# Row stores and accumulator and residual loads of the attention issued on ScalarE's queue

### What does this kernel compute?

```python
def _L0_attn_ref(x, gamma):
    energy = jnp.einsum('bit,bjt->bij', x, x)
    energy_new = jnp.max(energy, axis=-1, keepdims=True) - energy
    attention = jax.nn.softmax(energy_new, axis=-1)
    out = jnp.einsum('bij,bjt->bit', attention, x)
    return gamma * out + x
...
x = x + _layernorm(_L0_attn_ref(_layernorm(x, axis=-1), L0_attn_gamma), axis=-1)
x = x + _layernorm(_L0_ffn_ref(_layernorm(x, axis=-1), L0_ffn_weight, L0_ffn_bias, L0_ffn_lora_A, L0_ffn_lora_B, L0_ffn_lora_start_indices), axis=-1)
```

### What was edited?

`load_acc`, `load_res` and `store_x1` leave SyncE's program and stand in ScalarE's, with the same waits. Within a strip they move as well: the store and the accumulator load from slot 4 to slot 5, the residual load of strip m from its slot 6 to slot 1 of the next strip, and the normalisation of the next accumulator from slot 6 to slot 0 of the next strip, behind that slot's operand copy. The residual load of the last strip follows its `norm_att`.

```diff
@@ SyncE, in the strips
-                load_acc(b, 0)
...
-                        if s == 4:
-                            if m:
-                                store_x1(b, m - 1)
-                            if m + 1 < NP:
-                                load_acc(b, m + 1)
-                        if s == 6:
-                            load_res(b, m)
...
                 for i in range(NT):
-                    if i == 2:
-                        store_x1(b, NP - 1)
@@ ScalarE
+            def load_acc(b, m):
+                if m < 2:
+                    act.wait_ge(rl_done, 3 * (b * NP + NP - 1 + m))
+                else:
+                    act.wait_ge(x1_done, b * NT + 2 * (m - 1))
+                act.dma_start(acc[:, m % 2, :, :], x_pairs[b * NP + m]).then_inc(acc_dma[m % 2], DMA)
+
+            def load_res(b, m):
+                if m:
+                    act.wait_ge(x1_dma, DMA * (b * NP + m))
+                else:
+                    wait_energies(act, b, NE - 1)
+                act.dma_start(x_res[:, :, :], x_pairs[b * NP + m]).then_inc(res_dma, DMA)
+
+            def store_x1(b, m):
+                act.wait_ge(x1_done, b * NT + 2 * m + 2)
+                act.dma_start(x1d[b * NP + m], x_res[:, :, :]).then_inc(x1_dma, DMA)
...
-                        if m == 0 and s == 1:
-                            norm_acc(b, 0)
+                        if m == 0 and s == 0:
+                            load_acc(b, 0)
+                        if s == (0 if m else 1):
+                            norm_acc(b, m)
+                        if s == 1 and m:
+                            load_res(b, m - 1)
...
-                        if s == 6 and m + 1 < NP:
-                            norm_acc(b, m + 1)
+                        if s == 5:
+                            if m:
+                                store_x1(b, m - 1)
+                            if m + 1 < NP:
+                                load_acc(b, m + 1)
...
                     else:
                         norm_att(b, NP - 1)
+                        load_res(b, NP - 1)
+                    if i == 2:
+                        store_x1(b, NP - 1)
```

### Where does the old version spend its time?

One profiled execution on the slowest core, in us unless ns is written; L12 is line 12 of the kernel. 1 busy time (PEld: TensorE's weight loads), 2 busy tenths in 40 slices (PEclk: granted clock), 3 DMA queues, 4 the chain that ended last, 5 costly groups with the idle time before them and its releaser, 6 DMA issues. The chain is left out here.

```text
span 1488.0 us, 17349 instructions
## 1 busy us (share of the span) xinstructions
PE 1340.4 (90%) x6320; PEld 622.9 (42%) x6320; DVE 854.5 (57%) x1247; ACT 543.2 (37%) x528; POOL 783.4 (53%) x670
## 2 busy tenths in 40 slices
PE   4899987889998987999999988889989999889997
PEld 2344443344444433444454534434444443334443
DVE  5454656766765446577633255678766554654552
ACT  4413244343344332445420232534333443233331
POOL 5426456256666552677650355655555565444543
PEclk9999998999999999999999998989999999989998
DMA  7986635455566799899659574343566787986542
GB/s 186 215 213 234 198 102 163 128 165 154 163 181 163 184 215 241 236 221 235 168 121 206 186 238 150 102 144 101 152 182 193 204 220 180 229 207 151 148 128 71
DMA packets 385333, 263.30 MB, mean 177 GB/s; under 512 B 310976, under 2 KB 343488, under 8 KB 382944
## 3 DMA queue, kind: packets, MB, share of 16 engines
q1 hardware_dynamic: 366112, 237.81, 61.9%
q10 hardware_dynamic: 19136, 24.38, 5.1%
HBM read 127.40 MB, written 59.77 MB: 126 GB/s over the span
## 5 line engine op out<-in xcount | busy, mean ns | idle before, releaser
L541 PE MATMUL ring<-region,rings 128*128 128x512 f16 x1920 | 431.1, 384 | 26.9 <-DMA rings<-rings 22.1
L541 PE MATMUL ring<-xh,rings 128*128 128x512 f16 x1536 | 356.8, 391 | 45.5 <-DMA rings<-rings 37.3
L541 PE MATMUL ring<-region 128*128 128x512 f16 (+3 forms) x1920 | 372.8, 357 | 26.3 <-DMA region<-xh 26.2
L541 PEld LDWEIGHTS ring<-region,rings 128*128 128x128 f16 x1920 | 189.0, 99 | 261.7 <-issue 32.7
L541 PEld LDWEIGHTS ring<-region 128*128 128x128 f16 x1920 | 185.2, 101 | 209.3 <-issue 35.9
L541 PEld LDWEIGHTS ring<-xh,rings 128*128 128x128 f16 x1536 | 153.0, 101 | 234.4 <-issue 59.4
L810 DVE TENSOR_TENSOR rings<-temps,rings 128x1024 f16<-128x1024 f32 x80 | 150.8, 1886 | 81.8 <-ACT rings L1054 81.8
L541 PE MATMUL ring<-even,rings 128*128 128x512 f16 x768 | 175.9, 387 | 11.3 <-DVE xio L841 11.3
L841 DVE SCALAR_TENSOR_TENSOR xio<-ring,coef,xio 128x512 f32<-128x512 f32 x164 | 118.0, 746 | 88.8 <-PE ring L541 85.5
L1181 POOL TENSOR_SCALAR veps<-mv 128x1 f32<-128x1 f32 x128 | 55.0, 430 | 209.4 <-DVE mv L691 207.4
L1054 ACT ACTIVATE rings<-temps 128x1024 f16<-128x1024 f32 x80 | 83.8, 1051 | 140.6 <-POOL temps L1245 87.6
(11 more groups left out here) (100 smaller groups left out, 1246.0 us busy)
## 6 DMA issues: line engine op xcount, KB each, us to landing
xio<-in_L_attn_x SPq DMA_DIRECT2D x48, 1024.0 KB, 6.0
xio<-in_L_attn_x SPq DMA_DIRECT2D x32, 512.0 KB, 4.6
x_rows<-xio SPq DMA_DIRECT2D x16, 1024.0 KB, 6.0
region<-x_rows SPq DMA_DIRECT2D x32, 512.0 KB, 4.7
out_x<-region SPq DMA_DIRECT2D x32, 512.0 KB, 5.4
energies<-xio SPq DMA_DIRECT2D x56, 256.0 KB, 3.8
rings<-in_L_ffn_weight SPq DMA_DIRECT2D x16, 512.0 KB, 5.6
weights<-rings SPq DMA_DIRECT2D x16, 512.0 KB, 6.6
```

The costliest lines, as they stand in the source:

```text
L541: mm = nc.tensor.matmul(ps, lhs[u], rhs[v], start=first and n == 0, stop=last and n == 2, skip_group_check=onto)
```

### How long did it take before?

| | before |
|---|---|
| median of 3 runs | 1486.68 us (1478.9 to 1486.74) |
| profiled execution: time / span | 1489.81 us / 1488.0 us |
| mean granted clock of TensorE | 0.962 |
| TensorE busy | 1340.4 us, 90% |
| VectorE / ScalarE / GpSimd busy | 854.5 / 543.2 / 783.4 us |
| SyncE's DMA queue (q1) | 237.81 MB, 61.9% of 16 engines |
| ScalarE's DMA queue (q10) | 24.38 MB, 5.1% of 16 engines |

### What happened to the run time?

Run time went up by 3.1%.

| | before | after |
|---|---|---|
| median of 4 runs | 1485.94 us (1478.9 to 1486.74) | 1529.76 us (1526.55 to 1534.43) |
| ratio | 1 | 1.0308, 95% interval 1.0267 to 1.035 |
| span of the profiled execution | 1488.0 us | 1532.6 us |
| mean granted clock of TensorE | 0.962 | 0.950 |
| TensorE busy | 1340.4 us | 1350.2 us |

The account below looks back on a forecast made before the run. The prediction took TensorE, busy 90% of the span, to bound the attention, its gaps being transpose waits. A third of a ceiling of some 62 us, about 21 us, gave 1486.7 - 21 = 1466 us, range 1442 to 1490.

Parts of the forecast that it names:

- The change lets the transposes start without standing behind these 2 MB in one queue.: Strip borders: transposes no longer queue behind store and accumulator load; at one border TensorE idled 3.31 us, plus 1.45 us slowdown.
- The normalisation's wait of 5.94 us in the chain that feeds TensorE: ScalarE at a strip border: moving the accumulator normalisation behind one more operand copy takes this 5.94 us wait out.
- Issue cost on ScalarE: Three added DMA issues per strip on ScalarE, well under 1 us each, on an engine 37% busy.
- A third of a ceiling of 62 us: Attention: 48.0 us of transpose waits plus about 1.45 us for each of perhaps ten slowed products; about 21 us gained.
- The way to the other side: Strip borders: alternating packets, loads behind strip loads, longer ScalarE waits; 1 us more at 14 borders, about 1500 us; slower 0.14.

### Why was the prediction wrong?

The forecast was 1466 us, 20 us less than before; measured were 1529.76 us, 43.8 us more. The main cause: the row store and the accumulator load, 2 MB together, are now issued about 1 us ahead of a transpose that has less time to spare (4.0 us) than the one they delayed before (5.7 us): that of the left operand of the strip's last product, slot 6. At the strip border read from the trace, SyncE's program had issued that transpose first; it landed in 3.5 us and TensorE did not wait. Now it takes 10.1 us where 4.0 us are left. In nine of the 16 strips TensorE stands 5.2 to 7.0 us for it, 57.5 us in all, where the same nine products had waited 13.6 us before: 44 us more, about the size of the whole loss. The kernel before with nothing changed but this order, all of it still on SyncE's queue, took 1535.61 us, 1.0369 times its time, so the order alone is enough for the whole loss. With the two transfers put back in SyncE's program behind that transpose, and the rest of the change kept, the kernel took 1476.05 us (0.9979). Holding the pair back until that transpose had landed brought the changed kernel to 1501.52 us (1.0141), about half the way.

- *"The change lets the transposes start without standing behind these 2 MB in one queue."* This step failed. Having a queue to itself did not spare the transpose: it took 10.1 us with the pair (store and accumulator load) issued 1 us ahead of it in another queue, and 8.9 us with the pair 0.9 us ahead of it in its own. The Trainium skill, "DMA: Bandwidth & Descriptors", section "Issuing engines are not separate DMA queues", says that transfers issued by different engines run on the same 16 DMA engines and interleave. The two landing times fit that; they show the delay and not the packets.
- *The order within a strip was not followed through the diff.* The prediction read only the transpose that stood behind the pair before (slot 0, 8.8 us, 3.31 us of wait) and took it as what would improve. It did not ask which transpose the pair would meet once ScalarE issues it. SyncE's program had put the pair behind the transpose of slot 6 (`turn_left`), and no semaphore in the diff carries that order to another engine. The trace after shows it: the pair now follows the copy of an operand whose own transpose comes one slot later, while the transpose of slot 6 still waits for VectorE's 2.8 us of work on the low part.
- *The normalisation's wait of 5.94 us in the chain that feeds TensorE.* The wait did go, from 71.4 us in all to 7.4 us, and it was worth nothing measurable: with the pair put back with SyncE and the later normalisation and residual load kept, ScalarE waited 5.4 us for the accumulator and the kernel took 0.9979 of the time before (0.995 to 1.0008). So it had not been in the chain that sets the pace, although it stood right beside a gap of TensorE.
- *Issue cost on ScalarE.* Right: store and load took 0.34 and 0.45 us to issue, against a forecast of well under 1 us, and ScalarE's busy time stayed as it was (543.2 and 542.6 us).
- *A third of a ceiling of 62 us.* The ceiling only held what there was to win. The sum took the waits there were and had no term for a transpose that would land later than before. The first products of the strips did gain, but the new waits ahead of slot 6 outgrew that: all waits for transposes grew by 43.2 us (59.3 to 102.5), and TensorE's busy time by 9.8 us with the mean granted clock down from 0.962 to 0.950, while TensorE's other idle time fell by 8.4 us.
- *The way to the other side* named alternating packets of the two queues, a longer wait of ScalarE for the accumulator, and 1 us more at each border, 1500 us. It had the sign right and the step wrong. The loss was 5.2 to 7.0 us of waiting in each of nine strips, because the transpose that was hit was another one, and ScalarE waited less for the accumulator (7.4 us), not longer.

What stays open is the second queue's own price. With the pair on ScalarE's queue but issued 1.2 us behind the transpose, the kernel took 1505.62 us (1.0159), and with the same added work on ScalarE and the pair with SyncE 1485.18 us (1.002). So at that moment the second queue costs about 1.4 to 1.6%. With the pair ahead of the transpose no such price shows: 1.0308 with the second queue (and the other moves of the change), 1.0369 with one, and in the nine strips 57.5 and 56.3 us of waits. Why a transpose beside the other queue lands in 3.3 us in one strip and in 15.9 us in another, with the store 1.2 us behind it in both, was not settled. The Trainium skill, same page, section "Queues, rings and completion order", says that each DMA engine goes round its queues packet by packet. That would make a transpose in flight slower once bulk starts in another queue, where in one queue the bulk stands behind it. No run here shows the order of the packets, and the rule gives no reason for the difference between strips.

### What carries over to other kernels?

A transfer that moves to another engine's program loses its place behind the transfers it used to follow. Before such a move, list for each small, urgent transfer how long it has between issue and need (here 4.0 us and 5.7 us), and see which of them the bulk will now meet; a queue of its own protected none of them here. Where the order matters across two engines, it has to be made by a wait, and even then one queue with the bulk behind the urgent transfer was the faster arrangement here (1 against 1.0141 and 1.0159).

### What did the runs show of the hardware?

Bulk that ScalarE issued just behind a transpose on SyncE's queue made some of these transposes land very late. With the pair issued 1.2 us behind, a transpose landed 15.9 us after its issue, where in the kernel before, with the pair 1.2 to 2.4 us behind in the same queue, such transposes took 3.4 to 5.9 us in nine strips. While it was in flight the DMA engines had packets in work and moved little: 71 GB/s over 3 us with a share of 1.15, after 309 GB/s. With the pair held until the transpose of slot 6 had landed, the next transposes that had the store within 0.6 us of them took 12.3 to 14.4 us. In the changed kernel the longest landing of a left operand's transpose is 16.7 us, in the linear layer (issued at 1379.2 us, ScalarE's store at 1380.38). In the kernel before it is 9.3 us, and 10.6 us with the pair ahead of the transpose in the same queue.
